# Key 5 of an eight-head-group cross-attention multiplied from fp32r halves, and the VectorE order around group 0

### Which function is being tuned?

```python
x = x + self_attention(layernorm(x))             # 32 heads of 16, causal
h, r = layernorm(x), x
x = r + (h + cross_attention(rmsnorm(h) * ln_weight, ctx))
x = x + layernorm(x) @ sum_k(alphas[k] * bases[k]).T   # 4 sign matrices, 512 x 512

# cross_attention: 32 heads of 128, in the kernel 8 groups of 4 heads
q, k, v = (xn @ w_q.T), (ctx @ w_k.T), (ctx @ w_v.T)   # w_*: 4096 x 512
score = where(mask, q @ k.T + position_bias, -inf)
attn  = where(mask, softmax(score), 0) @ v
out   = attn @ w_out.T                                 # w_out: 512 x 4096
```

### What does the change do?

Key 5 joins the keys that are multiplied from halves. Its rows are copied ahead of group 0's exponentials, it is transposed at group 1, and its turned copy follows query 1's. On VectorE key 5's low halves and group 0's bias come ahead of the residual's `norm` and `x`; the sums of weight rows 0 are spread over two places like those of the others, group 0's maximum moves behind the first half of them and ahead of value 5's low halves, and weight rows 0 are turned at group 2 where it was group 1. `SUMMED[0]` is `(0, range(0, 2))` and `SUMMED[1]` is `(0, range(2, 4))`; the wait ahead of the residual's `norm` is gone.

```diff
--- before.py
+++ after.py
@@ -55,10 +55,10 @@
 
 
 BASES_BEHIND = {("out", 0): 1, ("query", 2): 2, ("query", 4): 3}
-SUMMED = {i: (i // 2, range(i % 2 * NK // 2, (i % 2 + 1) * NK // 2)) for i in range(2, NG)}
-TURNED = {1: 0, 4: 1, 6: 2, 7: 3}
-SPLIT_KEYS = (6, 7)
-KEY_TURNED = {3: 6, 5: 7}
+SUMMED = {i: (i // 2, range(i % 2 * NK // 2, (i % 2 + 1) * NK // 2)) for i in range(NG)}
+TURNED = {2: 0, 4: 1, 6: 2, 7: 3}
+SPLIT_KEYS = (5, 6, 7)
+KEY_TURNED = {1: 5, 3: 6, 5: 7}
 
 
 def matrix_order():
@@ -456,23 +456,25 @@
                 values_out(3)
                 kT_out(4)
                 rows_out(2)
+                hi(("key", 5), 0)
                 values_out(4)
+                hi(("key", 5), 1)
                 hi(("value", 5), 0)
                 qT_out(0)
                 hi(("value", 5), 1)
 
                 for i in range(1, NG):
+                    if i == 1:
+                        key_rows_out(5)
                     exps(i - 1, (0, 1))
                     if i >= 2:
                         heads_hi(i - 2)
                     exps(i - 1, (2, 3))
-                    if i == 1:
-                        kT_out(5)
                     if i == 2:
                         values_out(5)
                     if i == 4:
                         values_out(6)
-                    if i in KEY_TURNED:
+                    if i > 1 and i in KEY_TURNED:
                         key_rows_out(KEY_TURNED[i])
                     if i == NG - 1:
                         hi(("value", NG - 1), 0)
@@ -702,22 +704,25 @@
                 nc.vector.tensor_scalar(mean_square[:], square[:], meanvar[:, 1, 1:2], EPS, ALU.mult, ALU.add).then_inc(s_ln[1], 1)
                 dve.wait_ge(s_rms, 1)
                 nc.vector.tensor_scalar(attn[:], norm[:], rstd[:, 1:2], rms[:], ALU.mult, ALU.mult).then_inc(s_ln[1], 1)
-                dve.wait_ge(s_ln[1], 8)
+                lo(("key", 5), 0)
+                lo(("key", 5), 1)
+                dve.wait_ge(s_madd, 1)
+                make_bias(0)
                 nc.vector.tensor_scalar(norm[:], x1[:], meanvar[:, 1, 0:1], rstd[:, 1:2], ALU.subtract, ALU.mult).then_inc(s_ln[1], 1)
                 dve.wait_ge(s_ln[1], 9)
                 nc.vector.tensor_tensor(x[:], x1[:], norm[:], ALU.add).then_inc(s_resid, 1)
-                dve.wait_ge(s_madd, 1)
-                make_bias(0)
-                sum_weights(0)
+                sum_weights(*SUMMED[0])
+                bias_max(0)
                 lo(("value", 5), 0)
                 lo(("value", 5), 1)
                 dve.wait_ge(s_valid, 1)
 
                 for i in range(1, NG):
-                    bias_max(i - 1)
+                    if i >= 2:
+                        bias_max(i - 1)
                     make_bias(i)
+                    sum_weights(*SUMMED[i])
                     if i >= 2:
-                        sum_weights(*SUMMED[i])
                         heads_lo(i - 2)
                     inverse_sums(i - 1)
                     normalise(i - 1)
@@ -725,12 +730,12 @@
                         filled = ("value", 6) if i == 3 else ("key", 5 + i // 2)
                         lo(filled, 0)
                         lo(filled, 1)
-                    if i == 4:
+                    if i in (2, 4):
                         weights_lo(TURNED[i])
                     if i < NG - 1:
                         lo(("out", i - 1), 0)
                         lo(("out", i - 1), 1)
-                        if i in (1, 6):
+                        if i == 6:
                             weights_lo(TURNED[i])
                     else:
                         lo(("value", NG - 1), 0)
@@ -842,7 +847,8 @@
                 def turn_key(g):
                     n = SPLIT_KEYS.index(g)
                     pe.wait_ge(s_krows, n + 1)
-                    pe.wait_ge(s_wlo, n + 1)
+                    if n >= 1:
+                        pe.wait_ge(s_wlo, n)
                     turn(keyTurnPS, attn).then_inc(s_krturn, 1)
 
                 def turn_rows(n, src, ready, count):
@@ -1009,7 +1015,7 @@
                     pe.wait_ge(s_w, WSTEPS * (o + 1))
                     if o >= 1:
                         pe.wait_ge(s_wlo, o)
-                        pe.wait_ge(s_kTout, SPLIT_KEYS[min(o, 2) - 1] + 1)
+                    pe.wait_ge(s_kTout, SPLIT_KEYS[min(o, 2)] + 1)
                     turn(weightTurnPS, wsum[:, o % WSUM, :]).then_inc(s_wturn, 1)
```

### What does the profiler show before the change?

How to read it: one execution, slowest core, us unless ns; L and a number is a source line. 1 busy time by engine, 2 the same in 40 slices (tenths; PEclk the granted TensorE clock), 3 DMA queues, 4 the chain that set the end, 5 groups by cost and what they waited for, 6 DMA issues and landing times.

```text
span 158.8 us, 2869 instructions; the slowest of 8 cores (157.1 to 158.8 us)
## 1 busy us (share of the span) xinstructions
PE 152.3 (96%) x1094; PEld 132.8 (84%) x1094; DVE 119.0 (75%) x191; ACT 91.1 (57%) x222; POOL 4.5 (3%) x14
## 2 busy tenths in 40 slices
PE   7889699999999999999999999999999999999993
PEld 7754388988867797999898898898898999998992
DVE  1345135977999987976696996996997969998972
ACT  3104209769899703539387297297294864799210
POOL 2100000000010021000000000000000000000010
DMA  5999999999999999999999999999999950000001
GB/s 113 139 313 287 282 318 339 336 347 326 322 306 298 331 343 307 332 298 306 337 329 338 334 282 340 343 333 333 319 356 334 314 210 10 0 0 0 0 4 66
DMA packets 10957, 40.60 MB, mean 256 GB/s; under 512 B 1344, under 2 KB 4672, under 8 KB 6976
## 3 DMA queue, kind: packets, MB, share of 16 engines
q1 hardware_dynamic: 10944, 40.42, 79.0%
HBM read 40.15 MB, written 0.26 MB: 254 GB/s over the span
## 4 chain that ended last, share of the span: by engine, by line
PE 79%; DMA 8%; DVE 5%; SPq 4%; ACT 2%; issue 1%; DVEq 0%
PE psum L821 31%; PE psum L799 9%; PE psum L801 9%; PE psum L800 9%; DMA raw<-in_key 8%; PE psum L784 6%; PE psum L966 5%; PE psum L1004 4%; SPq L272 2%; DVE split_lo L516 2%; PE psum L869 2%; SPq L291 1%; ACT probs L352 1%; DVE probs L536 1%; PE psum L887 1%
## 5 line engine op out<-in xcount | busy, mean ns | idle before, releaser
L516 DVE TENSOR_TENSOR split_lo<-raw,split_hi 128x1024 fp32r<-128x1024 f32 x36 | 43.2, 1231 | 5.4 <-ACT split_hi L343 5.4
L343 ACT ACTIVATE split_hi<-raw 128x1024 fp32r<-128x1024 f32 x36 | 36.5, 1050 | 0.3 <-DMA raw<-in_value 0.3
L821 PE MATMUL psum<-xT,raw 128*128 128x128 f32 x256 | 29.9, 275 | 0.0
L821 PEld LDWEIGHTS psum<-xT,raw 128*128 128x128 f32 x256 | 29.5, 192 | 0.4
L821 PE MATMUL psum<-ctx,raw 128*128 128x128 f32 x192 | 23.5, 276 | 1.1 <-DMA raw<-in_key 1.1
L821 PEld LDWEIGHTS psum<-ctx,raw 128*128 128x128 f32 x192 | 22.4, 192 | 2.0 <-DMA raw<-in_key 1.3
L394 ACT ACTIVATE xprobs<-xprobs,xnmax 128x128 f32<-128x128 f32 x32 | 12.5, 392 | 17.1 <-DVE xnmax L570 17.1
L352 ACT ACTIVATE probs<-probs,nmax 128x128 f32<-128x128 f32 x32 | 12.4, 390 | 8.0 <-DVE nmax L540 7.9
L799 PE MATMUL psum<-split_hi,cT_hi 128*128 128x512 f32 x36 | 15.4, 428 | 0.0
L800 PE MATMUL psum<-split_lo,cT_hi 128*128 128x512 f32 x36 | 14.3, 396 | 0.0
L801 PE MATMUL psum<-split_hi,cT_lo 128*128 128x512 f32 x36 | 14.2, 396 | 0.0
(11 more groups left out here) (128 smaller groups left out, 236.3 us busy)
## 6 DMA issues: line engine op xcount, KB each, us to landing
raw<-in_query SPq DMA_DIRECT2D x8, 1024.0 KB, 14.4
raw<-in_out SPq DMA_DIRECT2D x8, 1024.0 KB, 13.1
raw<-in_key SPq DMA_DIRECT2D x7, 1024.0 KB, 15.4
raw<-in_value SPq DMA_DIRECT2D x7, 1024.0 KB, 16.7
pos<-in_pos SPq DMA_DIRECT2D x8, 256.0 KB, 14.4
raw<-in_own_q SPq DMA_DIRECT2D x4, 256.0 KB, 8.0
raw<-in_value SPq DMA_DIRECT2D x2, 512.0 KB, 8.9
raw<-in_key SPq DMA_DIRECT2D x2, 512.0 KB, 13.0
```

The costliest lines, as they stand in the source:

```text
L343: nc.scalar.activation(half_of(split_hi, PLACE[m] % SPLIT, half), half_of(raw, slot(m), half), ACT.Copy).then_inc(s_hi, 1)
L516: nc.vector.tensor_tensor(half_of(split_lo, PLACE[m] % SPLIT, half), half_of(raw, slot(m), half), half_of(split_hi, PLACE[m] % SPLIT, half ...
L821: ins = nc.tensor.matmul(dst[:, h * P:(h + 1) * P], weights, rows[:, c, :], start=c == 0, stop=c == DC - 1)
```

### How long did it take before?

| what | before |
| --- | --- |
| two runs | 161.01 and 181.64 us |
| profiled execution, its own time | 160.55 us |
| its span on the slowest core (core 6) | 158.8 us |
| spans of the eight cores | 157.1 to 158.8 us |
| mean granted TensorE clock | 0.999 to 1.000 |
| busy: PE, DVE, ACT, POOL | 152.3, 119.0, 91.1, 4.5 us |
| chain that ended last: PE, DMA, DVE | 79%, 8%, 5% |
| DMA, 40.60 MB | mean 256 GB/s |
| 71.1 to 80.2 us (group 1): PE, DVE, ACT busy | 9.10, 6.27, 5.80 us |
| 80.2 to 91.6 us (group 2): PE, DVE, ACT busy | 11.40, 9.58, 7.70 us |

### What was expected?

TensorE was taken to bound the kernel. Query 2 was to begin at 63.33 + 17.10 - 0.77 + 0.44 - 0.44 + 1.7 = 81.4 us; with 0.44 behind, net +1.4: 162.0 us against 160.55, range 160.1 to 164.5.

### Did it help?

Slower: a run takes 0.58% more time than it did.

| what | before | after |
| --- | --- | --- |
| ratio of the times, 95% interval | 1 | 1.0058 [1.0032, 1.0085] |
| lowest time | 159.72 us | 160.84 us |
| span of the profiled execution's slowest core (core 6) | 158.8 us | 160.0 us |
| spans of the eight cores | 157.1 to 158.8 us | 157.4 to 160.0 us |
| start of query 0 to start of query 2, eight cores | 17.06 to 17.10 us | 17.14 to 17.15 us |

The account below looks back on a forecast made before the run.

Parts of the forecast that it names:

- 0.33 us saved on TensorE: On TensorE, key 5's 32 whole matmuls (3.57 us) become 12 halves (2.8 us) and four transposes (0.44 us), saving 0.33 us.
- wait of 1.7 us: At the turn of probabilities 0, TensorE arrives at about 76.0 us and waits some 1.7 us for normalise 0 (77.6).
- the prediction's way to the other side: ScalarE and VectorE run ahead enough that the turn of probabilities 0 finds them ready; only 0.33 us saved, time 160.3 us.
- Key 5's low halves as a part of the delay: On VectorE before normalised scores 0: two more low halves at 1.22 us each; maximum 0 ends at 71.2 us.
- The moved weight turn adds 0.44 us behind query 2: On TensorE, the 0.44 us weight turn leaves the stretch before query 2 and follows it in group 2.
- The delay neither grows nor is repaid: From group 2 on, VectorE's work, some 10.7 us, fits into a group's 11.4 to 11.9 us, so the delay stays.
- the loads keep up: The rows of value 5 come free later, but loads queue deep enough; no size given.

### Why the predicted wait was there, and half as long

The prediction was a cost of 1.4 us: 0.33 us saved on TensorE against a wait of 1.7 us for the normalised scores of group 0 (normalise 0). The main cause of the measured outcome is that wait: 2 us of weight sum 0, and value 5's low halves, stand between group 0's maximum (maximum 0) and its normalisation, and TensorE waits 0.63 us for the result. With what the transposes behind the gap lose the wait costs 0.85 us. With the second half of the sum alone moved behind normalise 0, the stretch from query 0 to query 2 fell from 17.15 to 16.30 us, and the way from query 0 to the end from 96.15 to 95.33 us, 0.33 us below the 95.67 us of before, which is what the prediction's way to the other side had (its 160.3 us should read 160.2, 160.55 less 0.33).

- TensorE saves 0.33 us on key 5: right. 32 whole matmuls of 3.57 us became 12 of 0.23 to 0.24 us and four transposes of 0.44 us, and with the same order the kernel with the halves took 0.35 us less than the one without.
- The wait of 1.7 us (its terms, 77.6 less 76.0, give 1.6): right in kind, twice too large; this is the step that failed. Normalise 0 was to end 14.4 us after the start of query 0 and ended 13.4 us after it (77.13 less 63.72 us), while the matmuls ahead of the turn were done at 12.8 us, as forecast. The prediction added up durations of VectorE's rows, but neighbours overlap: the instructions that each take 0.68 to 0.69 us start 0.60 us apart where the next waits for nothing. From the low halves of key 5 to the end of normalise 0 the prediction had 11.0 us and the trace has 10.4. The low halves had also begun earlier, and were done 3.0 us after the start of query 0 instead of 3.4. A wait is a difference of two long sums, so 1.0 us off in 14.4 left 0.6 us idle in place of 1.6; the 0.22 us that the transposes lose behind a gap were not in the prediction and bring the cost to 0.85.
- Key 5's low halves as a part of the delay: wrong. By the prediction's order VectorE would reach maximum 0 about 0.6 us behind the scores (69.8 us, with the scores done at 63.33 + 3.57 + 1.40 + 0.89 = 69.2), and this is part of the 1.0 us above. With the new order and key 5 whole, VectorE idled 5.43 us until scores 0 came, and TensorE still waited: the kernel took 0.84 us more than before, and the timed ratio was 1.0062 [1.0012, 1.0111]. Maximum 0 cannot begin before the scores, and what is put ahead of it fits into the hole; only the order behind it counts. In the changed kernel the two meet almost exactly: the first half of the sum ended at 69.71 us and the scores let maximum 0 begin at 69.79.
- The moved weight turn adds 0.44 us behind query 2: right, 0.42 us measured between query 2 and query 7. It is no loss in itself, as the stretch ahead has it no more.
- The delay neither grows nor is repaid, and the loads keep up: right. Behind the wait, groups 2 to 6 differ by the moved turn alone, and on core 6 the chain from there to 152 us holds no load and no wait for VectorE, which was busy 10.4 of the 11.8 us of group 2.
- Time outside the spans: the prediction had no term for it, and on average it grew by some 0.6 us.

In sum: -0.76 for key 5's matmuls, +0.44 for its transposes, -0.44 for the weight turn that left, +0.85 for the wait gives +0.09 us up to query 2, where 0.07 was measured, and with 0.42 behind it +0.5 us. That is 0.3% of the time. The timed ratio of 1.0058 [1.0032, 1.0085] is 0.9 us (0.5 to 1.4). The rest is looked for outside the spans, where more than enough is found, though in executions taken at different times: an execution of the changed kernel took on average 2.38 us more than the span of its slowest core (1.71 to 2.98), one of the kernel before 1.74 (1.70 to 1.78). The kernel with the new order and key 5 whole had 1.70 to 1.80 us there; the two others with key 5 in halves had 2.00 to 2.61 (the sum moved) and 2.31 to 2.76 (the old order). So the time outside the spans goes with key 5's halves and not with the order; why it does, no run here shows. It also hides the gain of the kernel with the sum moved, whose timed ratio against before was 0.9999 [0.9949, 1.0049].

The overlap first as the trace has it: bias 0 (0.69 us) began at 66.65 and norm, which does not need its result, at 67.25 us, 0.60 us later. Where the next operation needs the result it began behind the end: the bias is added to the scores at 69.79 us in 0.69 us, and the maximum of the sum is taken from 70.52 us, 0.73 us later. The Trainium skill has figures for both. Its page "VectorE: DVE Perf Modes", in the section on the TRN2 errata, gives a float32 tensor_tensor add of N columns (N + 151)/0.96 ns, 691 ns at 512; the trace agrees with 0.69 us. Its page "Vector Engine (DVE) Microarchitecture Reference", in 5.2, puts back-to-back operations, measured on 32-bit integers, at 1.0417 ns a column and about 75 ns each. At 512 columns that makes an estimate of 608 ns; the float32 operations of this trace agree with 0.60 us. A single duration says when one result is there; a row of operations that do not wait for each other is to be added at the shorter figure.

### What carries over to other kernels?

Work for a side product is put behind the step that the busiest engine waits for, not only "somewhere in the group": ask between which two events it stands. Here the place of the second half of the sum behind normalise 0 gave 0.84 us in the stretch from query 0 to query 2 and cost nothing seen behind it, as its user came a group later. An engine that waits for a result has a free hole in front of it and a chain behind it: VectorE had 5.43 us idle ahead of the scores with key 5 whole, so 2.4 us added there were free, while the 2 us of the sum, added behind together with value 5's low halves, left TensorE waiting. When a wait is forecast as a difference of two sums, take starts from the timeline, not durations, and give its size a range of its own.

### What did the runs show of the hardware that had not been expected?

The idle time between the records is less than what a wait costs TensorE. In the kernel with the sum moved (core 6) the turn began at 74.18 us, 12.69 us after the start of query 0, while the record of the matmul ahead of it ran until 74.34: without a wait the records overlap. In the changed kernel the turn began 13.47 us after it, 0.78 us later, though the idle time shown is 0.63; and the next matmuls followed 0.49 us behind it instead of 0.43. Together that is 0.84 us.

The time beyond the span of the slowest core differs between kernels: 1.70 to 1.80 us in 24 executions of the two kernels with key 5 whole, 1.71 to 2.98 us in 29 of the three with key 5 in halves.

In the kernel with key 5 in halves and the sum and maximum in their old places, TensorE stood idle for 1.79 us and soon after for 0.51 us more; on core 6 it was busy 1.21 of 3 us between 74 and 77 us. On five of the eight cores the granted clock then fell (on core 6 to 0.63 on average from 77 to 80 us and 0.80 from 80 to 83, so the lower of its two levels, 1.2 GHz, for a part of each), and on three it stayed at 1.00 behind the same gaps (1.21 or 1.22 us busy in the same 3 us). The chain of waits on core 6 shows matmuls of 512 columns at both levels:

```profile
77.57 1.90 PE psum L970 x8
79.47 0.43 PE psum L802
79.90 0.43 PE psum L803
...
81.48 0.23 PE psum L804
81.72 0.89 PE psum L1008 x8
```

Eight matmuls of scores took 1.90 us, where the full clock takes 1.16 on core 3, and one of 512 columns 0.43 us in place of 0.23. In the stretch from query 0 to query 2 it cost those cores 1.4 to 1.6 us over the three whose clock held. The Trainium skill, "TensorE: Matmul & The Clock Gate", has in Part 1 starts 426.7 ns apart at 512 columns for the cold array; the trace agrees with its 0.43 us.
